# A recommendation tower on one core: Gram pieces between half passes of the last picks, layer three on VectorE, twelve tables picked

### What is the reference?

```python
e = jnp.stack([tbl_0[ids[:, 0]], ..., tbl_25[ids[:, 25]]], axis=1)      # 512 x 26 x 128
combined = jnp.concatenate([dense[:, None, :], e], axis=1)              # 512 x 27 x 128
interactions = jnp.einsum('bfd,bgd->bfg', combined, combined)
iu, ju = jnp.triu_indices(27, k=1)
z = jnp.concatenate([dense, interactions[:, iu, ju]], axis=1)
h = jnp.concatenate([z, dense], axis=1)                                 # 512 x 607
h = jnp.maximum(h @ W_top1 + b_top1, 0.0)                               # 512 x 512
h = jnp.maximum(h @ W_top2 + b_top2, 0.0)                               # 512 x 256
y = h @ W_top3                                                          # 512 x 1
```

### What was edited?

- Twelve tables are picked (eleven of 1000 rows and one of 1250), and 14 features are gathered, so four more gathers in all. The groups are three tables alone, a pair, the 1250-row table alone, and three pairs.
- The last two groups are picked in two passes each: the first 256 samples of both, then the last 256 of both. Between the chunks of the second passes stand pieces (a quarter of a block, 32 matmuls) of the Gram products of tiles 0 and 1.
- The later Gram blocks are also cut into pieces, between the layers' products.
- Layer two puts samples on partitions (4 matmuls of 256 columns for a tile in place of 8 of 128). Layer three is done on VectorE: an addition of the bias, then one instruction that clips at zero, multiplies with the weights and sums. The output goes out in four stores, one for a tile, one float from each partition.
- The first table's high parts are multiplied before its low parts; ScalarE makes its last one-hot too. The one-hot ids of a group are loaded behind its tables, and the weights in another order.

```diff
+    groups = ([[k] for k in range(SINGLES)] + [[SINGLES, SINGLES + 1], list(MEDIUM)]
+              + [[k, k + 1] for k in range(SINGLES + 2 + PICKED_MEDIUM, NP, 2)])
+    passes = ([(g, ALL) for g in range(GROUPS - 2)] + [(g, HALF_A) for g in range(GROUPS - 2, GROUPS)]
+              + [(g, HALF_B) for g in range(GROUPS - 2, GROUPS)])
...
-            def gram_products(t, k):
-                if k == 0:
+            def gram_piece(t, k, i):
+                if k == 0 and i == 0:
                     wait_evacuated(pe, NQ * (t + 1) - 1)
-                    pe.wait_ge(picked_copied, GROUPS)
+                    pe.wait_ge(picked_copied, A_PASSES if t < TILES // 2 else PASSES)
                     pe.wait_ge(dense_copied, 1)
...
-                for r in range(RUN):
+                for r in range(i * RUN // PIECES, (i + 1) * RUN // PIECES):
...
+            pick_begin(8)
+            for c in range(3):
+                pick_next(8, c)
             transpose_quartet(2, 0)
+            for c in range(3, 7):
+                pick_next(8, c)
+                gram_piece(0, 0, c - 3)
+            pick_next(8, 7)
+            gram_piece(0, 1, 0)
+            pick_begin(9)
+            for c in range(3):
+                pick_next(9, c)
+                gram_piece(0, 1, c + 1)
             transpose_quartet(2, 1)
+            for c in range(3, 7):
+                pick_next(9, c)
+                gram_piece(1, 0, c - 3)
+            pick_next(9, 7)
+            gram_piece(1, 1, 0)
             layer1_dense(0)
+            gram_piece(1, 1, 1)
             layer1_dense(1)
-            gram_products(0, 0)
-            gram_products(0, 1)
+            gram_piece(1, 1, 2)
             transpose_quartet(2, 2)
-            gram_products(1, 0)
-            gram_products(1, 1)
+            gram_piece(1, 1, 3)
+
+            layer1_pairs(0, 0)
             transpose_quartet(2, 3)
-            gram_products(2, 0)
-            layer1_pairs(0)
+            layer1_pairs(0, 1)
+            layer1_pairs(0, 2)
...
+                for n in range(first, end):
+                    half, m = divmod(n, NH)
+                    pe.wait_ge(h1_made_dve if half else h1_made_act, NH * t + m + 1)
+                    last = nc.tensor.matmul(h2_ps[t % 2], h1[t % 2][:, n, :], w2_sb[:, n, :], start=n == 0, stop=n == N1 - 1)
...
+            def weigh(t):
...
+                dve.tensor_tensor(h2_shifted, h2_ps[t % 2], b2_rows, ALU.add).then_inc(h2_shifted_made, 1)
+                dve.wait_ge(h2_shifted_made, t + 1)
+                dve.scalar_tensor_tensor(h2_weighted, h2_shifted, 0.0, w3_rows, ALU.max, ALU.mult,
+                                         accum_out=y_columns[:, t:t + 1]).then_inc(y_made, 1)
...
-            sp.dma_start(out, y_all).then_inc(out_written, 16)
+                sp.dma_start(out[:, t * P:(t + 1) * P].rearrange("o p -> p o"), y_columns[:, t:t + 1]).then_inc(out_written, 16)
```

More of the change, by code:

```diff
@@ L19 @@
 T_BANKS = 2
+PIECES = 4
 WARM_UP = 10
+SINGLES = 3
 PICKED_SMALL = 11
-PICKED_MEDIUM = 2
+PICKED_MEDIUM = 1
 SMALL_CHUNKS = 8
@@ L50, in dlrm_tower, with chunks_of_table, dve_chunks, dve_number @@
     assert D == P and B == 512 and NF == 27 and KP == FC * ND and TILES == 4 and N1 == 4 and N2 == 2 and NQ == 4
-    assert PICKED_SMALL % 2 == 1
-    groups = [[0]] + [list(range(k, min(k + 2, NP))) for k in range(1, NP, 2)]
+    MEDIUM = range(SINGLES + 2, SINGLES + 2 + PICKED_MEDIUM)
+    groups = ([[k] for k in range(SINGLES)] + [[SINGLES, SINGLES + 1], list(MEDIUM)]
+              + [[k, k + 1] for k in range(SINGLES + 2 + PICKED_MEDIUM, NP, 2)])
     GROUPS = len(groups)
-    LAST = GROUPS - 1
-    def small(k):
-        return k < PICKED_SMALL
+    ALL, HALF_A, HALF_B = slice(0, B), slice(0, B // 2), slice(B // 2, B)
+    passes = ([(g, ALL) for g in range(GROUPS - 2)] + [(g, HALF_A) for g in range(GROUPS - 2, GROUPS)]
+              + [(g, HALF_B) for g in range(GROUPS - 2, GROUPS)])
+    PASSES = len(passes)
+    A_PASSES = PASSES - 2
+    assert SINGLES == 3 and GROUPS == 8 and PICKED_SMALL % 2 == 1 and PICKED_MEDIUM in (1, 2)
+    def chunks_of_table(k):
+        return MEDIUM_CHUNKS if k in MEDIUM else SMALL_CHUNKS
     def chunks(g):
-        return SMALL_CHUNKS if small(groups[g][0]) else MEDIUM_CHUNKS
+        return chunks_of_table(groups[g][0])
     def table_rows(k):
[L64 to L71, removed]
+        return sum(MEDIUM_ROWS if n in MEDIUM else SMALL_ROWS for n in range(k)), P * chunks_of_table(k)
+    def dve_chunks(p):
+        return chunks(passes[p][0]) - 1
+    def dve_number(p, c):
+        return sum(dve_chunks(h) for h in range(p)) + c
     def hi_count(k):
@@ L114, in dlrm_tower @@
         w2_sb = sb("w2_sb", [P, N1, H2])
-        w3_sb = sb("w3_sb", [P, N2])
         b1_sb = sb("b1_sb", [P, N1])
-        b2_sb = sb("b2_sb", [P, N2])
+        y_columns = sb("y_columns", [P, TILES])
         tower = [table[i][:].rearrange("p c d -> p (c d)") for i in range(2)]
         h1 = [tower[0][:, i * H1:(i + 1) * H1].rearrange("p (n s) -> p n s", s=P) for i in range(2)]
-        h2 = [tower[1][:, i * H2:(i + 1) * H2].rearrange("p (n s) -> p n s", s=P) for i in range(2)]
-        y_all = tower[1][0:1, 2 * H2:2 * H2 + B]
+        h2_shifted = tower[0][:, 2 * H1:2 * H1 + H2]
+        b2_rows = tower[1][:, 0:H2]
+        w3_rows = tower[1][:, H2:2 * H2]
+        h2_weighted = tower[1][:, 2 * H2:3 * H2]
         transposed_ps = [psum(f"transposed_ps{i}", [P, T_PER_BANK, P]) for i in range(T_BANKS)]
@@ L126, in dlrm_tower @@
         picked_ps = [psum(f"picked_ps{i}", [P, 2, B]) for i in range(2)]
-        h1_ps = [picked_ps[1 - LAST % 2][:, half, :] for half in range(2)]
-        h2_ps = picked_ps[LAST % 2]
+        h1_ps = [picked_ps[PASSES % 2][:, half, :] for half in range(2)]
+        h2_ps = [picked_ps[1 - PASSES % 2][:, i, 0:H2] for i in range(2)]
         def h1_products(t, n):
@@ L165, in dlrm_tower @@
         layer1_done = [sem(f"layer1_done{half}") for half in range(2)]
-        layer2_done = [sem(f"layer2_done{half}") for half in range(2)]
-        layer3_done = sem("layer3_done")
+        layer2_done = sem("layer2_done")
         h1_made_act = sem("h1_made_act")
         h1_made_dve = sem("h1_made_dve")
-        h2_made_act = sem("h2_made_act")
-        h2_made_dve = sem("h2_made_dve")
+        h2_shifted_made = sem("h2_shifted_made")
         y_made = sem("y_made")
         out_written = sem("out_written")
-        N_WEIGHT_DMAS = 6
+        tower_loaded = sem("tower_loaded")
+        N_WEIGHT_DMAS = 4
         ACT_EVACUATIONS = 2 * NQ
[L178 to L183, removed]
         def wait_evacuated(engine, m):
@@ L276, in _ @@
                     read_pairs(t, c)
-            sp.wait_ge(y_made, TILES)
-            sp.dma_start(out, y_all).then_inc(out_written, 16)
-            sp.wait_ge(out_written, 16)
+            for t in range(TILES):
+                sp.wait_ge(y_made, t + 1)
+                sp.dma_start(out[:, t * P:(t + 1) * P].rearrange("o p -> p o"), y_columns[:, t:t + 1]).then_inc(out_written, 16)
+            sp.wait_ge(out_written, 16 * TILES)
         @block.gpsimd
@@ L302, in _, with pick_chunk @@
         def _(pe):
-            def pick_chunk(g, c, onehot):
-                i, n = g % 2, chunks(g)
+            def pick_chunk(p, c, onehot, parts=(table_hi, table_lo)):
+                g, samples = passes[p]
+                width = samples.stop - samples.start
+                n = chunks(g)
                 for a in range(len(groups[g])):
-                    for part in (table_hi, table_lo):
-                        last = nc.tensor.matmul(picked_ps[i][:, a, :], part[i][:, a * n + c, :], onehot[:, a, :],
+                    for part in parts:
+                        last = nc.tensor.matmul(picked_ps[p % 2][:, a, 0:width], part[g % 2][:, a * n + c, :], onehot[:, a, 0:width],
@@ L309, in pick_chunk, with pick_begin @@
                                                 start=c == 0 and part is table_hi, stop=c == n - 1 and part is table_lo)
                 return last
[L312 to L323, removed]
-                    pe.wait_ge(onehot_made_dve, m + 1)
[L325 to L328, removed]
+            def pick_begin(p):
+                g = passes[p][0]
+                if p >= 2:
+                    pe.wait_ge(picked_copied, p - 1)
+                pe.wait_ge(hi_made, hi_count(groups[g][-1]))
+                pe.wait_ge(lo_made, hi_count(groups[g][-1]))
@@ new lines, in pick_next, with pick @@
+            def pick_next(p, c):
+                if c < dve_chunks(p):
+                    m = dve_number(p, c)
+                    pe.wait_ge(onehot_made_dve, m + 1)
+                    pick_chunk(p, c, onehot_dve[m % DVE_RING]).then_inc(onehot_used_dve, 1)
+                else:
+                    pe.wait_ge(onehot_made_act, p + 1)
+                    pick_chunk(p, c, onehot_act[p % ACT_RING]).then_inc(picked, 1)
+            def pick(p):
+                pick_begin(p)
```

(177 more changed lines are left out.)

124 lines of the change are left out of this document (51 added, 73 removed).

### What did one profiled run look like?

One profiled execution on the slowest core, in us unless ns is written; L12 is line 12 of the kernel. 1 busy time (PEld: TensorE's weight loads), 2 busy tenths in 40 slices (PEclk: granted clock), 3 DMA queues, 4 the chain that ended last, 5 costly groups with the idle time before them and its releaser, 6 DMA issues.

```text
span 123.5 us, 3447 instructions
## 1 busy us (share of the span) xinstructions
PE 103.5 (84%) x1520; PEld 87.1 (71%) x1520; DVE 67.8 (55%) x103; ACT 56.0 (45%) x77; POOL 59.4 (48%) x60
## 2 busy tenths in 40 slices
PE   4967599999999999959999743459999896299993
PEld 4944488888878888738889643348999786199791
DVE  0289998999899986498404314353071314231111
ACT  5065459898797954798003311333143101232130
POOL 2188788887877978888877878600000000000000
PEclk9999999999999999999999999655799999958999
DMA  3998967859695899972121214425103200022200
GB/s 59 287 411 242 311 223 268 335 157 366 194 323 195 234 371 277 274 221 66 36 58 43 70 44 95 126 74 100 49 17 71 68 19 0 5 39 63 60 0 1
DMA packets 8483, 18.06 MB, mean 146 GB/s; under 512 B 2478, under 2 KB 4394, under 8 KB 8396
## 3 DMA queue, kind: packets, MB, share of 16 engines
q1 hardware_dynamic: 6660, 14.17, 36.7%
q0 software_dynamic: 1664, 3.41, 10.5%
q10 hardware_dynamic: 144, 0.26, 1.3%
HBM read 16.67 MB, written 1.16 MB: 144 GB/s over the span
## 4 chain that ended last, share of the span: by engine, by line
PE 44%; DMA 22%; DVE 15%; issue 11%; ACT 6%; SPq 0%
DMA table<-pick_tables 22%; PE picked_ps L381 12%; PE gram_ps L352 10%; PE picked_ps L308 8%; DVE onehot_dve L470 7%; PE picked_ps L398 6%; DVE table_lo L475 4%; PE picked_ps L368 3%; PE transposed_ps L336 3%; DVE onehot_dve L519 2%; ACT table_hi L567 2%; PE picked_ps L405 1%; DVE feat L488 1%; ACT feat L595 1%; DVE gram L494 1%
## 5 line engine op out<-in xcount | busy, mean ns | idle before, releaser
L297 POOL DMA_INDIRECT rows<-tbl,ids_sb x52 | 58.5, 1125 | 19.6 <-issue 15.5
L308 PE MATMUL picked_ps<-onehot_dve,table_hi 128*128 128x512 f32 x96 | 38.5, 402 | 3.2 <-DVE onehot_dve L470 2.0
L308 PE MATMUL picked_ps<-onehot_dve,table_lo 128*128 128x512 f32 x96 | 37.9, 395 | 0.0
L470 DVE TENSOR_SCALAR onehot_dve<-wanted,row_small 128x1024 fp32r<-128x1024 int32 x35 | 23.8, 746 | 1.3 <-PE picked_ps L308 1.3
L308 PEld LDWEIGHTS picked_ps<-onehot_dve,table_hi 128*128 128x128 f32 x96 | 18.0, 188 | 8.4 <-issue 2.9
L352 PE MATMUL gram_ps<-feat 128*27 128x27 f32 x1024 | 12.9, 200 | 10.9 <-issue 8.3
L308 PEld LDWEIGHTS picked_ps<-onehot_dve,table_lo 128*128 128x128 f32 x96 | 18.0, 188 | 4.0
L352 PEld LDWEIGHTS gram_ps<-feat 128*27 128x27 f32 x1024 | 11.2, 112 | 13.1 <-issue 9.5
L494 DVE COPY gram<-gram_ps 27x432 f32<-27x432 f32 x16 | 9.7, 607 | 16.8 <-PE gram_ps L352 16.7
L606 ACT COPY gram<-gram_ps 27x432 f32<-27x432 f32 x16 | 8.1, 508 | 22.8 <-PE gram_ps L352 22.7
L567 ACT CAST table_hi<-table 128x1024 fp32r<-128x1024 f32 (+1 forms) x12 | 13.1, 1090 | 11.9 <-DMA table<-pick_tables 11.7
(11 more groups left out here) (34 smaller groups left out, 71.5 us busy)
## 6 DMA issues: line engine op xcount, KB each, us to landing
table<-pick_tables SPq DMA_DIRECT2D x10, 512.0 KB, 5.9
wanted<-pick_ids SPq DMA_DIRECT2D x6, 512.0 KB, 4.3
table<-pick_tables SPq DMA_DIRECT2D x2, 640.0 KB, 6.7
rows<-tbl,ids_sb POOLq DMA_INDIRECT x52, 3.8
w_pairs_sb<-w_pairs SPq DMA_DIRECT2D x1, 702.0 KB
pairs<-gram_dram SPq DMA_DIRECT2D x12, 58.5 KB
table<-pick_tables SPq DMA_DIRECT2D x2, 256.0 KB, 4.6
w_dense_sb<-w_dense SPq DMA_DIRECT2D x1, 512.0 KB
```

Source lines behind the costliest of these rows:

```text
L297: pool.indirect_dma_start(rows[t % (TILES - 1)][:, f, :], None, tables[f], bass.IndirectOffsetOnAxis(ap=ids_sb[:, t, f:f + 1], axis=0)).th ...
L308: last = nc.tensor.matmul(picked_ps[i][:, a, :], part[i][:, a * n + c, :], onehot[:, a, :], start=c == 0 and part is table_hi, stop=c == n ...
L470: dve.tensor_scalar(onehot_dve[m % DVE_RING][:, 0:n, :], wanted[i][:, 0:n, :], row_numbers(g)[:, c:c + 1], None, ALU.is_equal).then_inc(on ...
```

### What were the times without the change?

| what | value |
|---|---|
| time, median of 3 runs | 124.83 us (123.83 to 126.43) |
| profiled execution, its own time | 125.69 us |
| its span in the profile | 123.5 us |
| TensorE busy | 103.5 us (84%) |
| VectorE busy | 67.8 us (55%) |
| ScalarE busy | 56.0 us (45%) |
| GpSimd busy | 59.4 us (48%) |
| DMA | 18.06 MB, mean 146 GB/s |

### What was predicted before the run?

TensorE's queue and its waits were taken to set the end. Tile 1's Gram 10 us earlier and about 2 us more behind it gave a span of about 111.5, plus 1.3 for timed runs: 112.5 us, range 106.5 to 119.

### Faster or slower?

Change in run time: +9.5%.

The changed kernel takes 136.37 us (median of 4 runs, 135.64 to 137.63) beside 124.99 us before: a ratio of 1.0955, 95% interval 1.0828 to 1.1082. It is slower by about 11 us. Times in this document are medians of all of a kernel's runs, while the ratios and their intervals count its fast runs alone, so a ratio need not be the quotient of the two medians beside it. The profiled execution took 136.19 us, with a span of 134.0 us, 10.5 us more than before.

A forecast was written before the change was run, and what follows sets the result against it.

The forecast's parts named there:

- its sum for the picks and the Gram: Picks and Gram of tiles 0 and 1: 65.3 - 4.7 + 2 + 8 = 70.6, about 71.5 with dense products.
- about 2 us more: Behind tile 1's Gram: full-clock layer products, less waiting for pairs and no layer three on TensorE give about 2 us.
- ends at about 70.6: End of tile 1's Gram: about 70.6, with dense products about 71.5 instead of 81.5, 10 us earlier.
- the last gather alone: Four more gathers move the last from 79.7 to about 85, just ahead of tile 3's transposes near 89.
- the prediction's rival: Half-width matmuls cost as much as full: 128 add 13 us, not 2; with four scattered stores about 127 us; slower 0.06.
- The rest is waiting for the copies out of two Gram banks: Gram of tiles 0 and 1 before: of 13.5 us TensorE works about 8, the rest is waiting for copies.
- The 2 us for the half passes: Last two pick groups cut into half passes: an estimated 2 us extra for twice the matmuls of half the width.
- The step from span to time: Whole kernel: the timed runs lie 1.3 us above the span.
- the 111.5 of the sum: Whole kernel: the forecast span, about 111.5 us.

The follow-up runs named there:

- the old order: The changed kernel with TensorE's order behind the Gram of tile 1 as in the kernel before, whole Grams ahead of the previous tile's pair products: 124.5 us.
- half of it: The changed kernel with only tile 2's pair products put back behind the whole Gram of tile 3, tile 1's left between Gram pieces: 126.71 us.
- all three edits: The changed kernel with one output store in rows, later transposes of tiles 1 and 2, and the old order behind tile 1's Gram: 114.29 us.

### Why was the prediction wrong?

The prediction was 112.5 us, 12.3 less than before; the kernel took 136.4. Three steps failed, and they cost 21 us together; with the three taken out, its sum for the picks and the Gram came out.

**The main cause: TensorE's order behind the Gram of tile 1, 11 us.** The prediction said that this stretch would give "about 2 us more", with "less waiting for pairs". It grew by 14.3 us, from 42.0 to 56.3, and this order and the stores are in it. TensorE ran its program in order: the trace shows it standing at one item while later ones had what they need. The change moved pair products (layer one's products with a tile's pairs) ahead of Gram work that didn't need them, and the pairs weren't back from DRAM: TensorE stood 10.9 us in three waits (3.3, 2.8 and 4.8), and 1.4 us with the old order. The worst place is the second: the last transposes and the Gram of tile 3 stood behind tile 2's pairs, which came at 101.9, though the last gather had been issued by 85.4. The pair products between its pieces then stretched that Gram from 4.4 to 8.0 us. So the last tile's way through copy, DRAM and back started at 112 us and not at 101.6, and after a wait of 4.8 us its pair products ran at a granted clock of 0.55 and took 5.18 us, not 2.94. With the old order alone put back the kernel took 124.5 us beside 124.4 for the kernel before, against 135.6 with the new one; with only tile 2's pairs put behind tile 3's Gram it took 126.7 against 135.5, timed beside it. The prediction added up TensorE's work there and put nothing for the 5.3 to 6.5 us that the pairs of a tile take from the end of the copies to the first landing of the read (79.4 to 85.85 for tile 1, 113.25 to 118.6 for tile 3).

**The Gram of tile 1 "ends at about 70.6", or 71.5 with the dense products: 77.7, a loss of 6 us.** The sum took out a table and put in the Gram, but not a wait for gathered rows, which TensorE transposes four features of a tile at a time (a quartet). Only six tables are now picked ahead of tile 1's first quartet, nine before, and it needs 18 gathers instead of 17. The 18th landed at 39.35: TensorE stood 5.5 us, and the first ten picks behind it ran at half clock. The prediction looked at the last gather alone (about 85; 85.4 measured), not at each quartet's. With the transposes one or two passes later the kernel took 129.6 us, about 6 less. With this edit, the old order and a store in rows together the Gram of tile 1 ended at 71.5 us, which is what the sum had.

**The four output stores, 5 us.** They stood in the prediction's rival only, without a price of their own. The last result was made at 126.8 us and the span ended at 134.0: 7.2 us for 128 floats from 128 partitions, where one row of 512 floats from one partition took 1.6. With the old order put back it was 7.4 (114.4 to 121.8). Turned into four rows of 512 bytes in one store, with transpose and copy, it was 2.3. The Trainium skill, on the page "DMA: Bandwidth & Descriptors", section "Specifications", names 512 B as the smallest transfer for line rate and says that below it a read-modify-write is done. The trace agrees in direction (stores of 4 bytes a partition landed after 5.5 to 8.0 us); that the read-modify-write is what takes the time, no run here shows.

**"The rest is waiting for the copies out of two Gram banks": wrong in kind.** The waits of the kernel before put 8.3 us of the Gram's idle time to nothing that the profile names, in pauses of up to 2.4 us in the middle of a block, and none to those copies: the copies of tile 0's two blocks had ended by 71.0 and 74.9, well ahead of the place where tile 1 needed each bank. In pieces between picks the pauses went, and 1.9 us are left at tile 3. So the gain was real, for another reason than the one given; the pauses come with the count of instructions, as the last section says.

**The rival fell.** It said that a half-width matmul may cost as much as a full one: 0.114 us against 0.236 (9.45 us for 40, before). At 0.236 its 64 extra matmuls would have cost 15 us, not the 13 it gave. It named the slower side with a time of 127 us for a cause that isn't there.

**Two terms of the sum.** The 2 us for the half passes came out by luck. The halves cost nothing by themselves; the switch between picks and Gram pieces does, about 0.2 us each (four half-width picks take 0.67 us beside a Gram piece, and 4 x 0.114 = 0.46 among themselves), and eleven of them make 2.2. The step from span to time was too small: 1.3 us, where the profiled execution of the kernel before took 125.69 us with a span of 123.5, so 2.2.

What was right: with those three costs removed the kernel took 114.3 us, and its profiled execution had a span of 111.9, beside the 111.5 of the sum. So what is left of the change (Gram pieces between half passes, one table less, the lone tables, layers two and three) brings about 10 us as a whole, and the three costs took 21. Its parts weren't run one by one, so which of them brings how much isn't shown.

### What carries over to other kernels?

When work is moved in an engine's queue, walk the queue item by item: what it needs, when that lands, and what stands behind it that could have run. An engine that gets ahead of its inputs pays twice, in the wait and in the granted clock behind it (here 4.8 us of wait, and then 5.18 us for products that took 2.94). Finer interleaving helps while all pieces are ready (Gram between picks) and hurts where one of them waits for a trip through DRAM; and a result laid along partitions has to be priced to its last store.

### What did the runs show of the hardware that was not expected?

- A store of 128 floats, one from each partition, took 5.5 to 8.0 us to land, in each of its four issues, and 5.4 to 7.9 with the old order put back; in the kernel before the span ended 1.6 us after the issue of a store of 2 KB from one partition, and so it did after one of four rows of 512 bytes (123.04 to 124.6).
- Long runs of small matmuls on TensorE pause: the unbroken Gram of tile 3 once for 1.76 us with the old order back, for 1.93 us with half of it and for 2.31 us with all three edits; in the kernel before, five such waits cost 8.3 us. The profile names nothing that ends them, but the trace shows when they come. In the kernel before the pauses that begin at 70.43, 74.70, 78.52 and 83.97 stand exactly 127 matmuls apart, in the middle of blocks, and 16 KB transfers of the instruction queue (q8) start at 70.10, 74.20, 77.72 and 81.88; the longest, at 105.04, has one at 105.18. That points to the loading of instructions. Between the picks of the changed kernel, where as many matmuls take longer, these transfers come every 3.4 to 3.8 us and no pause goes with them. No run tried it.
- A matmul of half the columns costs half, 0.114 against 0.236 us, though its weights are loaded anew.
